# The context's projections moved from the front into attention 1, and the list behind attention 2 reordered

## The edit

The first stage projects x alone. The context's chunks are loaded into `hb` one at a time, and their turns (`C_t`), K (`C_k`) and V (`C_v`) become 38 pieces of the ring, 2.6 steps apart, in attention 1's groups 0 to 2. ScalarE evacuates turns, V and K's high part, VectorE takes K's rest, GpSimd makes K's other two parts. The bias of V goes into the matmul. The first group's K, Q and V are loaded chunk by chunk. The index work is spread among x's chunks instead of standing behind chunk 0. GpSimd's memsets stand behind x's last split, and its split of the biases (seven, with `bv3`) stands ahead of attention 1 instead of inside it. In the list behind attention 2, pieces of the shared layer, the experts' last part and the queries of attention 3 change their order.

```diff
+C_PACE = 2.6
...
+            at = float(self.start[1])
+            for c in range(NC):
+
+                pieces = [("C_t", c, 0), ("C_t", c, 1)]
+                for w in range(2):
+                    pieces += [("C_k", c, w, 0), ("C_k", c, w, 1)] + [("C_v", c, w, half) for half in range(2 if c < NC - 1 else 1)]
+                for piece in pieces:
+                    self.where[int(at)][2].append(piece)
+                    if piece[0] == "C_v":
+                        self.sp.append((int(at) + 1.6, "cv", piece[1:]))
+                    elif piece[0] == "C_k" and piece[3] == 1:
+                        self.sp.append((int(at) + 3.6, "ck", piece[1:3]))
+                    elif piece == ("C_t", c, 1) and c < NC - 1:
+                        self.sp.append((int(at) + 1.7, "ctx", c + 1))
+                    at += C_PACE
...
-       + [("ED", 0), ("ED", 1), ("E_norm", 1), ("E_h", 1)] + [("E_mask", 1, e) for e in range(NE)]
-       + [("E_sw",), ("E_out", 0), ("E_out", 1), ("ED", 2), ("ED", 3), ("E_out", 2), ("E_out", 3)]
-       + [("Q3_norm", 0)] + both("Q3_x", 0)
-       + [i for c in range(NC) for i in ([("Q3_norm", c + 1)] if c < NC - 1 else []) + both("Q3_q", c)
-          + (both("Q3_x", c + 1) if c < NC - 1 else [])])
...
+       + [("E_mask", 0, e) for e in range(NE)] + [("E_norm", 1), ("E_sw",), ("ED", 0), ("ED", 1), ("E_h", 1)]
+       + [("E_mask", 1, e) for e in range(NE)] + [("E_out", 0), ("E_out", 1), ("ED", 2), ("ED", 3), ("E_out", 2), ("E_out", 3)]
+       + [("Q3_norm", 0)] + both("Q3_x", 0) + [("Q3_norm", 1)]
+       + [i for c in range(NC) for i in (both("Q3_x", c + 1) if c < NC - 1 else []) + both("Q3_q", c)
+          + ([("Q3_norm", c + 2)] if c < NC - 2 else [])])
...
+            def load_first(c):
+
+                for w in range(2):
+                    sp.wait_ge(parts_out[w], START + 48 * (c + 1))
+                sp.wait_ge(v_out, START + 16 * (c + 1))
+                at = slice(c * CH, c * CH + CH)
+                for blk in range(6):
+                    for stack, name, of in ((stackK, "k1", K_PARTS), (stackQ, "q1", Q_PARTS)):
+                        sp.dma_start(stack[0][D * blk:D * blk + D, :, at],
+                                     scr_qk[name][of[blk], 0:64, at].rearrange("(h d) q -> d h q", d=D))\
+                          .then_inc(sem(f"first_in_{c}"), 16)
...
+            for half in range(2):
+                pool.wait_ge(*((part_lo, START + 2 * NC) if half == 0 else (sem("ones_made"), START + 1)))
+                pool.memset(stackK[half][QROWS:QROWS + 3, :, :], 1.0).then_inc(sem("ones_made"), 1)
...
+            def split_ck(c, w):
+                n = 2 * c + w
+                empty(pool, plan.ring, ("C_k", c, w, 1))
+                pool.wait_ge(sem("ck_out"), START + 48 * n)
+                pool.tensor_copy(c_parts[1], c_rest).then_inc(sem("c_mid"), 1)
+                pool.wait_ge(sem("c_mid"), START + n + 1)
+                pool.tensor_tensor(c_parts[2], c_rest, c_parts[1], ALU.subtract).then_inc(sem("c_lo"), 1)
...
+            bias_parts()
             pool.wait_ge(sem("tr_A"), START + NC)
...
-                    if item == ("turn_acc", NC + 2):
-                        bias_parts()
-                    if item[0] == "B1_o" and item[2] == 0:
+                    if item[0] == "C_k" and item[3] == 1:
+                        split_ck(*item[1:3])
...
+                def high_k(c, w, oc):
+                    b = full(act, plan.ring, ("C_k", c, w, oc))
...
+                    act.wait_ge(sem("ck_out"), START + 48 * (2 * c + w))
...
+            def c_k(ring, c, w, oc):
+                empty(pe, ring, ("C_t", c, 1))
+                b = enter(ring, ("C_k", c, w, oc))
+                n = tiles_in(c) * P
+                for cc in range(2):
+                    mm = pe.matmul(ps[:, b, 0:n], wt[f"wk{w + 2}"][:, cc, oc * P:(oc + 1) * P], xT[:, cc, 0:n],
+                                   start=(cc == 0), stop=(cc == 1))
+                mm.then_inc(sem("ring_full_1"), 1)
...
+            pass_a(1)
+            read_index()
+            pass_a(2)
+            for r in range(R):
+                first_entry(r)
+            pass_a(3)
+            rows_to_move()
```

More of the change, by code:

```diff
@@ L152, in __init__ @@
         self.order = self.head + [i for w in self.where for slot in w for i in slot] + self.tail
-        self.ring = Ring(str(run), [i for i in self.order if i[0] not in self.NO_ENTRY], (), (4, 5, 6))
+        self.ring = Ring(str(run), [i for i in self.order if i[0] not in self.NO_ENTRY], ("C_t", "C_v"), (4, 5, 6))
     def lay(self, run):
@@ L166, in lay @@
         if run == 1:
+            at = float(self.start[1])
[12 more added lines that the diff above has]
+                    at += C_PACE
+            assert at + 5 < self.start[NC * (NG - 1)]
             last = 4 * (NG - 1)
@@ new lines @@
+MOE = (both("B2_o", 3) + both("SH_t", 0) + both("B2_wo", 3) + [("SH_up", 0, 0)] + both("B2_norm1", 3) + [("SH_up", 0, 1)]
+       + both("SH_t", 1) + both("B2_h", 3) + [("SH_norm", 0), ("SH_up", 1, 0)] + both("B2_wf", 3) + [("SH_h", 0)]
+       + both("B2_norm2", 3) + [("SH_up", 1, 1)] + both("B2_norm3", 3) + both("SH_dn", 0) + both("SH_t", 2)
+       + [("SH_norm", 1), ("G_h",)] + both("SH_up", 2) + [("SH_h", 1)] + both("SH_t", 3) + [("SH_norm", 2)] + both("SH_up", 3)
+       + both("SH_dn", 1) + both("XG_t") + [("GATE",), ("G_b",)] + four("EU", 0) + [("SH_h", 2)] + four("EU", 1)
+       + [("OH_t",)] + both("SH_dn", 2) + [("SH_norm", 3), ("GATE2",), ("G_x",), ("E_bias", 0), ("E_bias", 1)]
+       + four("EU", 2) + [("SH_h", 3), ("E_mul", 0), ("E_mul", 1), ("E_bias", 2)] + [("OB", e) for e in range(NE // 2)]
+       + both("SH_dn", 3) + [("G_s",), ("EU", 3, 0), ("EU", 3, 1), ("E_norm", 0), ("E_mul", 2)]
+       + [("OB", e) for e in range(NE // 2, NE)] + [("EU", 3, 2), ("EU", 3, 3), ("E_bias", 3), ("E_h", 0), ("E_mul", 3)]
+       + [("E_mask", 0, e) for e in range(NE)] + [("E_norm", 1), ("E_sw",), ("ED", 0), ("ED", 1), ("E_h", 1)]
[3 more added lines that the diff above has]
+          + ([("Q3_norm", c + 2)] if c < NC - 2 else [])])
@@ L444, in build @@
         parts = [[region(at + 512 * n, (2, CH), BF16) for n in range(3)] for at in (18432, 6144)]
-        vst = [region(at, (R, H, 32)) for at in (20480, 24576, 20480)]
+        vst = region(20480, (R, H, 32))
+        vst_c = w1[:, 0:2 * H * 32].rearrange("p (r h d) -> p r h d", h=H, d=32)
+        c_parts = [region(20480 + 512 * n, (2, CH), BF16) for n in range(3)]
+        c_rest = z2[:, :, :].rearrange("p r e -> p (r e)").rearrange("p (o q) -> p o q", q=CH)
         XT = (xT, accS)
@@ L609, in _ @@
                 sp.dma_start(dst, src).then_inc(sem("later_in"), 16)
+            for n, dst in bias_in_of.items():
+                sp.dma_start(dst, A[n].partition_broadcast(3)).then_inc(sem("bias_in"), 16)
             def store_parts(p, c, k, name, chunk=None):
@@ L624, in store_parts, with rows_of_v, store_v, store_ck @@
                 sp.dma_start(dst[2], parts[w][2]).then_inc(parts_out[w], 16)
[L626 to L629, removed]
+            def rows_of_v(w, at, n):
+                return scr_v[f"v{w + 1}"][at:at + n, :].rearrange("(r p) n -> p r n", p=P)
+            def store_v(c):
+                sp.wait_ge(v_staged, START + c + 1)
+                sp.dma_start(rows_of_v(0, c * CH, CH), vst.rearrange("p r h d -> p r (h d)")).then_inc(v_out, 16)
+            def store_ck(c, w):
+                n = 2 * c + w
+                dst = [scr_qk[f"k{w + 2}"][i, :, c * CH:(c + 1) * CH].rearrange("(o p) q -> p o q", p=P) for i in range(3)]
+                for part, (done, v) in enumerate((("c_hi", 2 * n + 2), ("c_mid", n + 1), ("c_lo", n + 1))):
+                    sp.wait_ge(sem(done), START + v)
+                    sp.dma_start(dst[part], c_parts[part]).then_inc(sem("ck_out"), 16)
+            def store_cv(c, w, half):
+                empty(sp, PLANS[1].ring, ("C_v", c, w, half))
+                for h in range(half, 2 if c == NC - 1 else half + 1):
+                    sp.dma_start(rows_of_v(w + 1, c * CH + 2 * P * h, 2 * P), vst_c.rearrange("p r h d -> p r (h d)"))\
+                      .then_inc(sem("cv_out"), 16)
+            def load_first(c):
[8 more added lines that the diff above has]
+                          .then_inc(sem(f"first_in_{c}"), 16)
+                sp.dma_start(vg[0].rearrange("p k h d -> p k (h d)")[:, R * c:R * c + R, :],
+                             scr_v["v1"][at, 0:128].rearrange("(k p) n -> p k n", p=P)).then_inc(sem(f"first_in_{c}"), 16)
             def load_kv(a, g):
@@ L721, in attend @@
                         store_h2(what)
+                    elif kind == "ctx":
+                        load_ctx(what)
+                    elif kind == "ck":
+                        store_ck(*what)
+                    elif kind == "cv":
+                        store_cv(*what)
                     else:
@@ L727, in _ @@
                 store_parts("A", c, 1, "q1")
```

(151 more changed lines are left out.)

150 lines of the change are left out of this document (66 added, 84 removed).

## What the kernel has to compute

```python
a = _mha(inputs, inputs, inputs, Wk1, Wv1, Wq1, Wo1, bo1, masked=True)
a = _layernorm(inputs + a, g1, b1)
c = _mha(context_seq, context_seq, a, Wk2, Wv2, Wq2, Wo2, bo2, masked=False)
c = _layernorm(c + c, g2, b2)
f = jax.nn.relu(c @ Wf + bf)
return _layernorm(c + f, g3, b3)
...
# then: a mixture of experts on 512 chosen rows and a shared layer on all,
# a third attention (K and V from the context), and a gated feed-forward
```

## The kernel as it stood

| what | value |
|---|---|
| time, median of 3 runs | 2334.13 us (2333.03 to 2338.89) |
| profiled execution: its own time, its span | 2339.38 us, 2337.4 us |
| TensorE busy in the span | 2160.2 us (92%) |
| VectorE, ScalarE, GpSimd busy | 1740.9, 1214.6, 297.2 us |
| x's last projection of K and Q ends | 77.5 us |
| first row tile of attention 1 | 163.76 us |
| first scores of attention 1 | 189.16 us |
| GpSimd's memset of the extra rows of K, two of them | 6.92 us each |
| first row maxima of attention 3 | 1531.18 us |

### Profiler output for the unedited kernel

How to read it: one execution, slowest core, us unless ns; L and a number is a source line. 1 busy time by engine, 2 the same in 40 slices (tenths; PEclk the granted TensorE clock), 3 DMA queues, 4 the chain that set the end, 5 groups by cost and what they waited for, 6 DMA issues and landing times.

```text
span 2337.4 us, 33497 instructions
## 1 busy us (share of the span) xinstructions
PE 2160.2 (92%) x11786; PEld 826.8 (35%) x11786; DVE 1740.9 (74%) x3304; ACT 1214.6 (52%) x1357; POOL 297.2 (13%) x468
## 2 busy tenths in 40 slices
PE   4859999999989999999999889589999999999898
PEld 2532333333333333333333244323333333332465
DVE  6459888887677989898887557578888888883321
ACT  2323566655544666666664533116666666667111
POOL 2431114212231000000000003200000000000000
PEclk8977999999999999999999899869999999999899
DMA  7875041503014105023001304233005031000100
GB/s 210 193 260 74 2 58 18 71 5 46 22 33 81 22 2 74 1 27 48 2 34 41 64 19 129 81 68 53 2 1 74 2 57 19 1 2 1 41 18 18
DMA packets 96973, 115.34 MB, mean 49 GB/s; under 512 B 11872, under 2 KB 80371, under 8 KB 96435
## 3 DMA queue, kind: packets, MB, share of 16 engines
q1 hardware_dynamic: 95730, 110.37, 23.0%
q0 software_dynamic: 1088, 2.89, 0.5%
HBM read 70.43 MB, written 43.06 MB: 49 GB/s over the span
## 4 chain that ended last, share of the span: by engine, by line
PE 79%; DVE 12%; issue 3%; DMA 2%; ACT 2%; SPq 1%; POOL 1%; POOLq 0%; DVEq 0%; ACTq 0%
PE ps L1378 22%; PE ps L1356 20%; PE ps L1410 18%; DVE mxb L1806 7%; PE ps L1532 4%; PE ps L1289 3%; PE ps L1541 2%; PE ps L1296 1%; PE ps L1238 1%; PE ps L1388 1%; PE ps L1475 1%; PE ps L1246 1%; PE ps L1279 1%; DMA scr_v<-arena 1%; PE ps L1290 1%
## 5 line engine op out<-in xcount | busy, mean ns | idle before, releaser
L1806 DVE TENSOR_REDUCE mxb<-ps 128x1 f32<-128x512 f32 (+4 forms) x2304 | 1355.2, 646 | 141.2 <-PE ps L1356 117.5
L1072 ACT ACTIVATE arena<-ps 128x1024 f32<-128x1024 f32 (+4 forms) x1152 | 1076.7, 985 | 681.5 <-PE ps L1410 679.9
L1356 PE MATMUL ps<-arena 96*128 96x512 bf16 (+2 forms) x2688 | 778.2, 347 | 40.3 <-DVE mxb L1806 26.4
L1410 PE MATMUL ps<-arena 99*128 99x512 bf16 (+3 forms) x2304 | 647.5, 374 | 7.7 <-DMA arena<-scr_m 7.0
L1378 PE MATMUL ps<-arena 128*32 128x512 f32 (+4 forms) x4608 | 598.5, 592 | 3.0 <-POOL arena L919 1.7
L1356 PEld LDWEIGHTS ps<-arena 96*128 96x128 bf16 x2688 | 216.7, 98 | 641.7 <-issue 513.7
L1410 PEld LDWEIGHTS ps<-arena 99*128 99x128 bf16 (+1 forms) x2304 | 213.1, 99 | 246.5 <-ACT arena L1072 36.2
L857 POOL CAST mparts<-mneg 16x128 bf16<-16x128 f32 x48 | 13.5, 281 | 1195.0 <-DVE mneg L1820 1185.0
L1378 PEld LDWEIGHTS ps<-arena 128*32 128x32 f32 (+1 forms) x4608 | 91.1, 108 | 200.4 <-issue 171.6
L1532 PE MATMUL ps<-xT,arena 128*128 128x512 f32 x192 | 85.8, 608 | 1.2 <-ACT xT L1006 1.2
L819 POOL TENSOR_TENSOR rs<-ve,mhalf 128x4 f32<-128x4 f32 (+1 forms) x34 | 35.2, 1035 | 384.7 <-DVE ve L1715 235.4
(11 more groups left out here) (230 smaller groups left out, 1332.3 us busy)
## 6 DMA issues: line engine op xcount, KB each, us to landing
arena<-scr_k SPq DMA_DIRECT2D x72, 256.0 KB, 8.7
arena<-scr_q SPq DMA_DIRECT2D x60, 256.0 KB, 13.1
scr_v<-arena SPq DMA_DIRECT2D x12, 1024.0 KB, 5.7
arena<-scr_v SPq DMA_DIRECT2D x12, 1024.0 KB, 18.2
scr_k<-arena SPq DMA_DIRECT2D x36, 256.0 KB, 3.3
scr_q<-arena SPq DMA_DIRECT2D x36, 256.0 KB, 2.3
arena<-scr_q SPq DMA_DIRECT2D x48, 64.0 KB, 2.4
scr_m<-mparts SPq DMA_DIRECT2D x144, 4.0 KB, 1.4
```

The costliest lines, as they stand in the source:

```text
L1072: act.activation(probs[2 * (s % 2) + pair][0:kn, :, c0:CH], ps[0:kn, 2 * pair:2 * pair + 2, c0:CH], ACT.Exp, scale=scales[plan.units[u][0] ...
L1356: mm = pe.matmul(ps[:, b, at:at + n], sq[0:QROWS, j, q0:q0 + P], sk[0:QROWS, j, kb * CH:kb * CH + n], start=True, stop=not masked)
L1410: mm = pe.matmul(ps[0:kn, j, c0:CH], sk[0:QROWS + 3, j, kt * P:kt * P + kn], sq[0:QROWS + 3, j, qc * CH + c0:qc * CH + CH], start=True, st ...
L1806: dve.tensor_reduce(dst, ps[:, b, 0:nj * n].rearrange("p (j n) -> p j n", j=nj), AX.X, ALU.max).then_inc(ring_free, 1)
```

## Expected

The prediction took TensorE to bound attention 1, so that work moved there is not hidden. 58 us won, 46 and 10 given back and 15 won made 17 us less: 2317 us, range 2293 to 2343.

## Timing with the edit

Slower: a run takes 2.4% more time than it did.

The kernel after takes 2394.54 us (2393.55 to 2395.84) against 2334.4 us in the same runs: a ratio of 1.0244, with a 95% interval of 1.0227 to 1.026. The change made it 60 us slower. The profiled executions have spans of 2392.2 and 2337.4 us, 54.8 apart; the one of the kernel before took 2339.38 us, some 5 more than its median.

The account below looks back on a forecast made before the run.

Parts of the forecast that it names:

- 58 us won in front: Before attention 1: first scores come near 131 us against 189.16 before, 58 us won, not 70.
- 46 and 10 given back in attention 1: In attention 1: the context's projections cost 46 us of TensorE's time and 10 us of added stalls.
- 15 won behind attention 2: Behind attention 2: turning the next chunk first and weighing shared rows under the expert matmuls win 15 us.
- the row tiles to wait for GpSimd's memsets: Before attention 1: two memsets of 6.92 us behind the last split at about 78 us; row tiles start near 93.
- the seven bias splits: Before attention 1: GpSimd splits seven biases before the first maximum, estimated at 28 to 30 us; six took 24.
- The work: In attention 1: K, V and turns of three chunks and a short one make about 50 us, less some 4.
- less 4 that would fill idle time: In attention 1: some 4 of the about 50 us of moved work fall into TensorE's idle time.
- The stalls: In attention 1: GpSimd's splits, ScalarE's evacuations between exponentials and the ring's three banks add 10 us.
- gaps of 3.7 us between the projections: Behind attention 2: TensorE stands 3.7 us between chunks' query projections, three times; turning the next chunk first fills that.
- The way to slower: In attention 1: 38 pieces each stall TensorE over a microsecond, 40 us instead of 10, 2347 us; slower 0.19.

## Afterwards

### Why the prediction was wrong

The prediction was 2317 us, from four terms: 58 us won in front, 46 and 10 given back in attention 1, 15 won behind attention 2. The kernel took 2394.5. Two steps failed: the price of the moved projections in attention 1, and the sign of the reordered list behind attention 2.

- **The front came out within 3 us.** x's projections were to end near 72 us, the row tiles to wait for GpSimd's memsets until 93, the first scores to come at 131. Measured: 71.9, 92.91, 133.87. The win is 55 us, not 58: the seven bias splits run from 94 to 128 us, 34 us and not 28 to 30, because they now go one bias at a time, 4.9 us each, where the kernel before split two in 7.9 us. It is a real win: with the moved projections left out altogether the kernel took 2291.9 us, and attention 1 took as long as before (481.2 us against 482.2).

- **The main cause: the context's projections cost attention 1 102 us, not 56.** Leaving them out took the kernel from 2394.5 to 2291.9 us. The term was built rightly, as work on the engine that bounds the stage plus stalls, but both parts were mis-sized.
  - The work was put at 46 us: 50 from the front's rows, less 4 that would fill idle time. TensorE's busy time grew by 66.8 us, of which the 38 pieces make 64.1. At the front's prices K, V and the turns work out to 23.0, 23.5 and 3.5 us; as short pieces they were 26.5, 29.5 and 4.5 us busy. V's bias, now added by matmuls, took 3.6 us that the sum had left out. Idle time was not filled on balance; it grew too.
  - The stalls were put at 10 us; TensorE's idle time grew by 35. More than half of that is one event: a load of the next group's K and V was issued just ahead of a store of V, so that the store took 17.4 us, its staging buffer stayed full, and TensorE stood 19.5 us. With that load moved behind the store the store took 3.6 us and the kernel 2375.0. The stall term had named GpSimd's splits, ScalarE's evacuations and the ring's banks, but not what the DMA queue holds when a store is issued. The splits did cost: with them left out on top of the moved load, the wait for causal cuts fell from 9.1 to 1.7 us and the kernel took 2364.4.
  - TensorE's time there counts one for one: with the load moved and half of K's and V's matmuls left out, attention 1 ended 20.5 us earlier for 20.9 us less of busy time.

- **Behind attention 2 the sign was wrong.** 15 us were forecast as won, most of it because turning the next chunk first would fill gaps of 3.7 us between the projections. Those gaps were over-read: the turn stood in them, and the idle time was 2.5 to 2.9 us each, 8.2 in all. They did go. But the step left out what the moved turn waits for. VectorE's order is the same before and after: the norm of a chunk stands behind the split of the projection two chunks earlier. Before, TensorE still had another chunk's turn and projection to do while that norm ran; now the turn comes right behind the projection whose split VectorE has to do first, and TensorE waits 7.45 us, twice. The stretch took 43.1 us instead of 34.4. With the old order alone it took 33.6, and the kernel 2386.1 us. The other moves in that list show no gain clear of the scatter: from attention 2's end to the first of these turns it took 133.9 us before, and from 130.8 to 137.8 in the seven kernels that have the new order of that part.

- **The warning was there in part.** The way to slower that the prediction named, stalls of 40 us and 2347 us, is near the 35 us of idle time in size. Its make-up was another: not over a microsecond at each piece, but one wait of 19.5 us, and the store held up an evacuation of V, not the maxima, whose way through DRAM TensorE waited for only once, ahead of the first scores. And with the idle time came 21 us more of work and 23 us of the list, its own eight and the 15 that were not won.

The Trainium skill, in Perfetto Trace Analysis, Optimization Strategy, says that where the most contended engine changes over time, interleaving such regimes may help. Here it did not: what was interleaved is TensorE's own work, and the stage it went into had 25 us of TensorE's idle time in 507.

In DMA: Bandwidth & Descriptors, Queues, rings and completion order, the Trainium skill says that each DMA engine takes its descriptors in ring order. The two durations of the same store agree with it: 17.4 us behind the load, 3.6 ahead of it.

What stays open: of the 102 us, 17.5 go with the moved load and 11.5 with the splits (by the ends of attention 1 in the profiled executions: 741.03, 723.56, 712.08 us). In the 73 that remain, TensorE is 60.8 us longer busy and 12.2 us longer idle than in the kernel before. Half of K's and V's matmuls were shown to be worth 20.5 of them; the rest was not divided further.

### What to carry to other kernels

Work that leaves an idle front for a stage was paid there in full, since it runs on the engine that bounds the stage; price it by how it will run there, in short pieces, not by its rows in one stretch, and count the instructions that the move adds. When a piece waits for a store through a single buffer, read the DMA queue's list together with the ring's: one load issued just ahead of such a store cost 19.5 us here. And when one entry of an ordered list is moved, look at what it waits for on every other engine: TensorE's turn moved ahead of a projection, and the norm that it needs stayed behind that projection's split on VectorE.

### What was not expected of the hardware

Half of the matmuls in a short piece is well over half of its time: 104 matmuls of 256 columns in V's pieces are 29.4 us busy, 52 are 17.1; 48 of 512 columns in K's pieces 24.4, 24 are 13.9. Issuing the store of V behind the load held SyncE for 11.8 us, where the next store's issue took 0.38. GpSimd's memset of 3 partitions by 8192 bf16 elements takes 6.9 us, and one of 128 partitions by 1024 f32 elements 0.96 us.
